# A recommendation tower: pair products in three tiles instead of four, and dots stored by pair

### Which function is being tuned?

```python
e = jnp.stack([tbl_f[ids[:, f]] for f in range(27)], axis=1)      # 512 x 27 x 128
dots = jnp.einsum('bfd,bgd->bfg', e, e)[:, TRIU_I, TRIU_J]        # 512 x 351
h = jnp.concatenate([e.reshape(512, -1), dots, dense_ctx], axis=1)
h = jnp.maximum(h @ W_top1 + b_top1, 0.0)
h = jnp.maximum(h @ W_top2 + b_top2, 0.0)
y = h @ W_top3
```

### Which lines change?

The pairs are numbered by distance: a pair of features is (f, f+d modulo 27), d from 1 to 13, and a tile holds all 13 distances of nine (eight) first features. A pair with f+d over 26 is read as its mirror image across the diagonal, further on in the same row order of the scratch. With that 351 pairs take three tiles instead of 470 places in four, and one tile of first-layer weights fewer is loaded and split. The dots are stored as 27 x 27 rows of 128 samples, so one pair is 512 contiguous bytes; every store writes 32 samples of each row. The loads wait for all four stores. `z` is split in parts of one and two tiles. The 16 dense features lie in two tiles. There are seven places for split features and six for raw weights, the weights come three in a step from the ninth step on, and the one-hot matrices are placed so that weights can follow one by one.

```diff
-W_SLOTS = 5
+W_SLOTS = 6
-SPLIT_SLOTS = 6
+SPLIT_SLOTS = 7
-BLOCKS = ((0, 11), (11, 18), (18, 23), (23, 27))
-NZ = len(BLOCKS)
-AUX = 1 + NDENSE
-ROW0 = (0, 0, 0, AUX)
+FAR = F // 2
+FS = ((0, 9), (9, 18), (18, F - 1))
+NZ = len(FS)
+AUX = 11
+ROW0 = (0, 0, AUX)
+TOP = tuple(a + (e - f) * FAR for a, (f, e) in zip(ROW0, FS))
+DENSE = ((NZ - 1, 1, 0, AUX - 1), (0, TOP[0], AUX - 1, NDENSE))
+HALVES = ((0,), (1, 2))
+LOADS_OF = (1, 3)
-for n_ in range((NA - 3) // 2):
-    more = ((("t", 3 + n_ // 2),) if n_ in (0, 2, 4) else ()) + (("w", 3 + 2 * n_), ("w", 4 + 2 * n_))
+w_ = 3
+for n_ in range(NA // 2):
+    more = ((("t", 3 + n_ // 2),) if n_ in (0, 2, 4) else ()) + tuple(("w", k) for k in range(w_, min(w_ + (2 if n_ < 8 else 3), NA)))
+    w_ += len([x for x in more if x[0] == "w"])
+def place(q):
+    return (q - CHUNKS) % HOT_SLOTS
+def free_after(k):
+    return max(q + 1 for q in range(CHUNKS) if k == W0 or HOT0 + place(q) // 2 == k)
         def ones(q):
-            b = q % HOT_SLOTS
-            return (w_hi, w_lo)[b // 6][:, HOT0 + b % 6, :]
+            b = place(q)
+            return (w_hi, w_lo)[b % 2][:, HOT0 + b // 2, :]
-        def store_dots(queue, r):
-            a, e = BLOCKS[r]
-            queue.dma_start(scratch[r], dots[:, a:e, :].rearrange("p g i -> p (g i)")).then_inc(dots_stored[r], 16)
+        def store_dots(queue, j):
+            dst = bass.AP(tensor=scratch.tensor, offset=j * QUAD, ap=[[P * F, F], [P, F], [1, QUAD]])
+            queue.dma_start(dst, dots[QUAD * j:QUAD * j + F, :, :]).then_inc(dots_stored, 16)
         def load_block(queue, r):
-            a, e = BLOCKS[r]
-            pairs, w = e * (e - a), (e - a) * QUAD
-            src = bass.AP(tensor=scratch[r].tensor, offset=0, ap=[[QUAD, pairs], [QUAD * w, 4], [1, QUAD]])
-            queue.dma_start(z[ROW0[r]:ROW0[r] + pairs, r, :].rearrange("p (j i) -> p j i", j=4),
-                            src).then_inc(z_loaded[r // 2], 16)
+            f, e = FS[r]
+            src = bass.AP(tensor=scratch.tensor, offset=(f * (F + 1) + 1) * P, ap=[[P * (F + 1), e - f], [P, FAR], [1, P]])
+            queue.dma_start(z[ROW0[r]:TOP[r], r, :], src).then_inc(z_loaded[r > 0], 16)
+        def load_far(queue):
+            src = bass.AP(tensor=scratch.tensor, offset=(FAR + 1) * P, ap=[[P * (F + 1), FAR], [1, P]])
+            queue.dma_start(z[TOP[-1]:TOP[-1] + FAR, NZ - 1, :], src).then_inc(z_loaded[1], 16)
...
-                mine = range(NZ) if t < T - 1 else (0, 2)
-                for r in mine:
-                    store_dots(nc.sync, r)
-                for r in mine:
-                    sp.wait_ge(dots_stored[r], 16 * (t + 1))
+                for j in range(4) if t < T - 1 else (0, 1):
+                    store_dots(nc.sync, j)
+                sp.wait_ge(dots_stored, 64 * (t + 1))
+                for r in range(NZ) if t < T - 1 else (0, 1):
                     load_block(nc.sync, r)
+                if t < T - 1:
+                    load_far(nc.sync)
...
-                if SPLITS[i] == ("w", HOT0):
-                    act.wait_ge(ones_used, CHUNKS)
+                kind, k = SPLITS[i]
+                if kind == "w" and HOT0 <= k <= W0:
+                    act.wait_ge(ones_used, free_after(k))
...
-            store_dots(nc.scalar, 1)
+            store_dots(nc.scalar, 2)
             store_dots(nc.scalar, 3)
             act.wait_ge(z_ready, 2 * (T - 1))
-            for r in (1, 3):
-                act.wait_ge(dots_stored[r], 16 * T)
-                load_block(nc.scalar, r)
+            act.wait_ge(dots_stored, 64 * T)
+            load_block(nc.scalar, 2)
+            load_far(nc.scalar)
...
-                v = slice(2 * h, 2 * h + 2)
+                v = slice(HALVES[h][0], HALVES[h][-1] + 1)
                 nc.vector.tensor_copy(z_hi[:, v, :], z[:, v, :]).then_inc(z_hi_ready, 1)
...
-                    for r in (2 * h, 2 * h + 1):
+                    for r in HALVES[h]:
                         for m in range(3):
...
-        [nc.dram_tensor(f"scratch{r}_dram", (P, (e - a) * QUAD), mybir.dt.float32, kind="Internal").ap()
-         for r, (a, e) in enumerate(BLOCKS)],
+        nc.dram_tensor("scratch_dram", (F * F, P), mybir.dt.float32, kind="Internal").ap(),
```

More of the change, by code:

```diff
@@ L63 @@
 DONE = {x: i + 1 for i, x in enumerate(SPLITS)}
-assert all(e * (e - a) + r <= P for (a, e), r in zip(BLOCKS, ROW0))
+assert TOP[0] + NDENSE - AUX + 1 <= P and TOP[1] <= P and TOP[2] + FAR <= P
 def features_summed(n):
     return min(GF * max(n, 1), GF * N - HELD)
+def place(q):
+    return (q - CHUNKS) % HOT_SLOTS
+def free_after(k):
+    return max(q + 1 for q in range(CHUNKS) if k == W0 or HOT0 + place(q) // 2 == k)
 def built(n):
@@ L158, in build @@
         dots_copied = sem("dots_copied")
-        dots_stored = [sem(f"dots_stored{r}") for r in range(NZ)]
+        dots_stored = sem("dots_stored")
         dense_loaded = sem("dense_loaded")
@@ L253, in _ @@
                     sp.wait_ge(z_ready, 2 * t)
-                sp.dma_start(z[1:AUX, NZ - 1, :], dense_t[:, t * P:(t + 1) * P]).then_inc(dense_loaded, 16)
+                for r, row, a, e in DENSE:
+                    sp.dma_start(z[row:row + e - a, r, :], dense_t[a:e, t * P:(t + 1) * P]).then_inc(dense_loaded, 16)
                 sp.wait_ge(dots_copied, 2 * (t + 1))
@@ L257, in _ @@
                     for h in range(2):
-                        sp.wait_ge(z_loaded[h], 32 * t)
-                mine = range(NZ) if t < T - 1 else (0, 2)
-                for r in mine:
-                    store_dots(nc.sync, r)
-                for r in mine:
-                    sp.wait_ge(dots_stored[r], 16 * (t + 1))
+                        sp.wait_ge(z_loaded[h], 16 * LOADS_OF[h] * t)
+                for j in range(4) if t < T - 1 else (0, 1):
+                    store_dots(nc.sync, j)
+                sp.wait_ge(dots_stored, 64 * (t + 1))
+                for r in range(NZ) if t < T - 1 else (0, 1):
                     load_block(nc.sync, r)
+                if t < T - 1:
+                    load_far(nc.sync)
             sp.wait_ge(y_t_ready, 1)
@@ L356, in _ @@
             for h in range(2):
-                act.wait_ge(z_loaded[h], 32 * (T - 1))
-            store_dots(nc.scalar, 1)
+                act.wait_ge(z_loaded[h], 16 * LOADS_OF[h] * (T - 1))
+            store_dots(nc.scalar, 2)
             store_dots(nc.scalar, 3)
             act.wait_ge(z_ready, 2 * (T - 1))
-            for r in (1, 3):
-                act.wait_ge(dots_stored[r], 16 * T)
-                load_block(nc.scalar, r)
+            act.wait_ge(dots_stored, 64 * T)
+            load_block(nc.scalar, 2)
+            load_far(nc.scalar)
             finish_h1(T - 1)
@@ L398, in copy_dots @@
                 if t > 0:
-                    for r in range(NZ):
-                        dve.wait_ge(dots_stored[r], 16 * t)
+                    dve.wait_ge(dots_stored, 64 * t)
                 for h in range(2):
@@ L407, in split_z @@
             def split_z(t, h):
-                dve.wait_ge(z_loaded[h], 32 * (t + 1))
-                if h == 1:
-                    dve.wait_ge(dense_loaded, 16 * (t + 1))
+                dve.wait_ge(z_loaded[h], 16 * LOADS_OF[h] * (t + 1))
+                if h == 0:
+                    dve.wait_ge(dense_loaded, 16 * len(DENSE) * (t + 1))
                 if t > 0:
                     dve.wait_ge(h1_done, 2 * t)
-                v = slice(2 * h, 2 * h + 2)
+                v = slice(HALVES[h][0], HALVES[h][-1] + 1)
                 nc.vector.tensor_copy(z_hi[:, v, :], z[:, v, :]).then_inc(z_hi_ready, 1)
@@ L667 @@
     pair_row[np.triu_indices(F, k=1)] = np.arange(pairs)
+    pair_row = np.maximum(pair_row, pair_row.T).reshape(-1)
     rest = np.full((NZ, P), -1)
-    for r, (a, e) in enumerate(BLOCKS):
-        rest[r, ROW0[r]:ROW0[r] + e * (e - a)] = pair_row[:e, a:e].reshape(-1)
-    rest[NZ - 1, 1:AUX] = pairs + np.arange(NDENSE)
+    for r, (f, e) in enumerate(FS):
+        rest[r, ROW0[r]:TOP[r]] = pair_row[(np.arange(f, e)[:, None] * (F + 1) + np.arange(1, FAR + 1)).reshape(-1)]
+    rest[NZ - 1, TOP[-1]:TOP[-1] + FAR] = pair_row[np.arange(FAR) * (F + 1) + FAR + 1]
+    assert sorted(x for x in rest.reshape(-1) if x >= 0) == list(range(pairs))
+    for r, row, a, e in DENSE:
+        rest[r, row:row + e - a] = pairs + np.arange(a, e)
     rest[NZ - 1, 0] = pairs + NDENSE
```

### What did one profiled run look like?

The page is one execution under the profiler, slowest core; times in us unless marked ns, Lnnn a source line. Parts: engine busy times, 40 slices in busy tenths (PEclk is TensorE's granted clock), DMA queues, the critical chain, the costliest instruction groups (busy, mean ns, idle before and its releaser), DMA issues.

```text
span 193.7 us, 3845 instructions
## 1 busy us (share of the span) xinstructions
PE 152.8 (79%) x1619; PEld 119.7 (62%) x1619; DVE 78.0 (40%) x148; ACT 61.6 (32%) x132; POOL 95.3 (49%) x103
## 2 busy tenths in 40 slices
PE   6998072299969882498996879999684999999774
PEld 4656051266848662377884858888564788878553
DVE  5999060629847640344421223412130225034213
ACT  2642120537369631245312304143120134141020
POOL 4787787627858774553675135666573500000000
PEclk9999759669999998559999699999967599999999
DMA  5973533245849882422521014312111123001500
GB/s 129 338 250 95 162 109 101 74 149 154 232 133 269 262 234 81 112 69 89 124 56 44 14 44 135 81 39 54 41 44 41 30 95 63 2 3 38 111 0 0
DMA packets 19911, 19.86 MB, mean 103 GB/s; under 512 B 10735, under 2 KB 13619, under 8 KB 19894
## 3 DMA queue, kind: packets, MB, share of 16 engines
q1 hardware_dynamic: 15566, 13.01, 22.1%
q0 software_dynamic: 3072, 6.30, 13.0%
q10 hardware_dynamic: 1256, 0.31, 0.7%
HBM read 17.83 MB, written 1.77 MB: 101 GB/s over the span
## 4 chain that ended last, share of the span: by engine, by line
PE 62%; issue 15%; ACT 8%; another core or an unknown queue 6%; DMA 5%; DVE 2%; SPq 0%; ACTq 0%; DVEq 0%
PE h_ps L515 42%; PE dot_ps L546 9%; PE tr_ps L488 6%; ACT w_hi L315 4%; PE h_ps L579 2%; PE dot_ps L500 2%; DMA emb_sm<-tbl_dram 2%; ACT emb_sm L302 2%; DMA z<-scratch_dram 2%; ACT emb_hi L307 1%; DMA scratch_dram<-dots 1%; PE h_ps L568 1%; DVE emb_lo L379 1%; DVE w_lo L394 0%
## 5 line engine op out<-in xcount | busy, mean ns | idle before, releaser
L284 POOL DMA_INDIRECT rows<-tbl_dram,idx x96 | 94.5, 985 | 58.4 <-issue 25.1
L515 PE MATMUL h_ps<-w_hi,emb_hi 128*128 128x512 f32 x108 | 48.0, 444 | 5.6 <-DVE emb_lo L379 4.3
L379 DVE TENSOR_TENSOR emb_lo<-tr_ps,emb_hi 128x384 fp32r<-128x384 f32 x32 | 17.8, 557 | 78.8 <-ACT emb_hi L307 64.9
L302 ACT ACTIVATE emb_sm<-tr_ps 128x384 f32<-128x384 f32 x32 | 17.9, 560 | 93.7 <-PE tr_ps L488 55.6
L515 PE MATMUL h_ps<-w_hi,emb_lo 128*128 128x512 f32 x108 | 44.7, 414 | 0.0
L515 PE MATMUL h_ps<-w_lo,emb_hi 128*128 128x512 f32 x108 | 44.7, 414 | 0.0
L515 PEld LDWEIGHTS h_ps<-w_hi,emb_hi 128*128 128x128 f32 x108 | 22.4, 207 | 11.0 <-DVE emb_lo L379 5.0
L546 PE MATMUL dot_ps<-emb_sm 128*32 128x27 f32 x1024 | 17.1, 205 | 13.8 <-issue 13.3
L546 PEld LDWEIGHTS dot_ps<-emb_sm 128*32 128x32 f32 x1024 | 14.3, 120 | 19.0 <-issue 17.3
L515 PEld LDWEIGHTS h_ps<-w_hi,emb_lo 128*128 128x128 f32 x108 | 21.8, 202 | 5.2
L515 PEld LDWEIGHTS h_ps<-w_lo,emb_hi 128*128 128x128 f32 x108 | 22.3, 206 | 3.9
(11 more groups left out here) (57 smaller groups left out, 118.0 us busy)
## 6 DMA issues: line engine op xcount, KB each, us to landing
w_raw<-w_emb_dram SPq DMA_DIRECT2D x24, 256.0 KB
rows<-tbl_dram,idx POOLq DMA_INDIRECT x96
w_raw<-w_rest_dram SPq DMA_DIRECT2D x4, 256.0 KB
emb_sm<-tbl_dram SPq DMA_DIRECT2D x3, 256.0 KB, 3.5
emb_sm<-w_emb_dram SPq DMA_DIRECT2D x3, 256.0 KB
w_raw<-tbl_dram SPq DMA_DIRECT2D x3, 256.0 KB
scratch_dram<-dots SPq DMA_DIRECT2D x4, 176.0 KB
w_raw<-w_dram SPq DMA_DIRECT2D x2, 256.0 KB
```

Of the source, the lines that this page charges most:

```text
L284: nc.gpsimd.indirect_dma_start(out=rows[:, i % ROW_SLOTS, c, :], out_offset=None, in_=tables[f][:, :], in_offset=bass.IndirectOffsetOnAxis ...
L302: nc.scalar.activation(dst, values(n).rearrange("p f b -> p b f"), ACT.Copy).then_inc(emb_sm_ready, 1)
L379: nc.vector.tensor_tensor(emb_lo[:, n % SPLIT_SLOTS, :, :], values(n), emb_hi[:, n % SPLIT_SLOTS, :, :].bitcast(fp32), ALU.subtract).then_ ...
L515: return nc.tensor.matmul(h1_ps[t % 2][:], lo if m == 2 else hi, (w_lo if m == 1 else w_hi)[:, w, :], start=start and m == 0, stop=stop an ...
```

### How fast was the old version?

| | before |
|---|---|
| time, median of 3 runs (lowest to highest) | 195.5 us (195.33 to 196.48) |
| the profiled execution: its time | 195.52 us |
| its span in the profile | 193.7 us |
| mean granted TensorE clock | 0.903 |
| TensorE busy with products | 152.8 us (79%) |
| VectorE busy | 78.0 us (40%) |
| ScalarE busy | 61.6 us (32%) |
| GpSimd busy | 95.3 us (49%) |
| DMA packets, those under 512 B | 19911, 10735 |

### What did the forecast say?

From about 42 us on, the chain of waits was taken as almost all TensorE. Fewer products and a narrower split against a longer last trip: 195.5 - 2.1 - 0.9 + 1.2 = 193.7 us, range 191.2 to 197.0.

### Faster or slower?

The edit cost 2.9% of the run time.

| | before | after |
|---|---|---|
| time, median of 10 runs each | 195.74 us (193.95 to 197.22) | 201.26 us (199.71 to 204.14) |
| ratio, 95% interval | | 1.0293 (1.0246 to 1.0341) |
| the profiled execution: time, span | 195.52, 193.7 us | 199.75, 197.9 us |
| TensorE busy with products | 152.8 us | 151.3 us |
| DMA packets, those under 512 B | 19911, 10735 | 23143, 14739 |

The change makes the kernel 2.9% slower. The ratio and its interval leave out one run after, the one of 204.14 us, which is in a slower state. The profiled execution after is among the shorter ones of its kernel, so the two profiles differ by 4.2 us of span where the medians differ by 5.5.

A forecast was written before the change was run, and what follows sets the result against it.

The forecast's parts named there:

- the last dots copied: First three sample tiles: nine fewer TensorE products, 2.1 us saved, if their dots return within the four groups left for it.
- their trip: Last trip of the dots, TensorE idle behind it: stores 2 us longer, loads 0.8 us shorter, +1.2 us in all.
- its last step: Last tile, first split of z: half as wide, about 0.2 us less.
- the products with z: Last tile: nine remaining products follow the wait for z, 0.7 us less.
- The stores' part of the trip: Last trip's stores, 4 x 729 pieces of 128 bytes: 2 us longer, part hidden behind issue and latency.
- The loads: Last trip's loads, 351 pieces of 512 bytes instead of 470 x 4 of 128: 0.8 us shorter.
- The condition for the first three tiles: First three tiles: the 2.1 us saving holds if their dots still come back within the four groups left for it.
- The strongest way to slower: Last tile: stores 4 us longer, TensorE's wait past 4 us, then half clock: 198.6 us; slower overall had chance 0.24.
- Weights and slots: Seventh feature place gains nothing; three weights a turn from the ninth turn: zero, uncertainty some 1.5 us.
- twelve products: TensorE products saved by three tiles of pairs: 2.1 us in the first three sample tiles, 0.7 us in the last.

### Why was the prediction wrong?

The prediction was 193.7 us, 0.9% faster, with a range of 191.2 to 197.0. Measured were 201.26 us, 2.9% slower (1.0246 to 1.0341). The main cause is the new stores: each writes 729 pieces of 128 bytes, and the way of the dots through DRAM becomes so long that TensorE waits for it in every tile. With four stores of 27 contiguous rows each in their place and all else as changed, the ratio was 1.0013 (0.9972 to 1.0054); that kernel brings the dots to wrong places of z, so it gives a price and not a solution.

Between the two profiles the 4.2 us add up so: the last dots copied 0.2 us earlier (2.1 were forecast), their trip 3.1 us longer (forecast 1.2), its last step, from the first split of z to the first product, 0.2 shorter (as forecast), the products with z 1.2 longer (forecast 0.7 shorter), the rest 0.3 longer.

- **The stores' part of the trip was mis-sized.** The prediction put the stores at 2 us longer, the loads at 0.8 us shorter, +1.2 us in all. From the copied dots to the first split of z the last trip grew from 5.53 to 8.66 us, +3.1. From the copy to the issue of the load that is waited for it grew from 2.54 to 6.19 us, +3.65 where 2 were put. The price per piece was not too low: 20 ns were estimated from the busy share of the stretch, 15.0 were measured. But the estimate spread the pieces evenly over 16 engines, and 11 packets were in flight on average; and it hid a part of them behind issue and latency, where these came on top. The stores' packets took 3.97 us from first to last instead of 1.40 (+2.6), the first one came 1.46 us behind the copy instead of 0.85 (+0.6; each store's issue took 0.79 us instead of 0.44), and from the last packet to the issue of that load it was 0.76 us instead of 0.28 (+0.5): before, a load waited for its own store alone.
- **The loads got shorter by less, and in their first part only.** Their number of pieces fell from 1880 to 351, and the chain has 2.44 us for them instead of 2.97, 0.5 us less where 0.8 were put. The issues went from 0.39 to 0.74 us each, and the split of the second part of z started 1.04 us behind the first; before it was 0.67, with no wait for a load. With the stores in long rows and the loads read as one ascending run, the number of pieces unchanged, the issues fell to 0.38 us and the ratio from 1.0013 to 0.9930.
- **The condition for the first three tiles failed.** The prediction gave 2.1 us to nine fewer products "if their dots still come back within the four groups". They did not: TensorE waited 2.6 us for z in those tiles, where it had not waited at all, and the last dots were copied at 177.66 us instead of 177.87. From the first tile's copied dots to the last tile's it was 88.7 us instead of 88.3. With long rows in the last tile alone the ratio was 1.0150 (1.0071 to 1.0228): about half of the loss arose there, half in the earlier tiles.
- **The strongest way to slower came true.** It was stated as stores 4 us longer, a wait of over 4 us and half clock behind it, 198.6 us. The stores' part was 3.65 us longer, the wait was 4.18 us, and nine products took 4.22 us instead of 2.08; the time was higher yet, for the waits of the earlier tiles were not in that sum. Not all of these 2.1 us are the clock's: the second part of z was ready only at 188.12 us, and six products at full clock (1.67 us in the run with long rows) would have ended at 189.8 instead of 191.15, so in this profile the lower clock costs about 1.3 us, by this estimate. A run with 13 products in the wait whose result nobody reads had a ratio of 1.0203, but with an interval that overlaps, and its profile, of the slowest of its five executions, still shows the clock falling after three products; how much of the median the clock takes stays open.
- **Weights and slots were worth nothing, as predicted.** With the slots and the two weights in a step put back and all else as changed, the ratio was 1.0295.
- **The three tiles do save time.** With stores in long rows and loads in one run the kernel was 0.7% faster than before (194.12 us; the dots come to wrong places there too), though its trip is still 5.89 us. That is about half of the 2.8 us put on twelve products.

How the 27 partitions come in: in the stores of 27 long rows the most frequent number of packets in flight was 9, in those of 32 rows 16, and pieces of 128 bytes from 32 partitions were through in 2.88 us against 3.97, in spite of more of them (ratio 1.0205 against 1.0293, intervals overlapping). The Trainium skill's page "DMA: Bandwidth & Descriptors" says in its section "Why a DMA increments its semaphore by 16 and not by 1" that a transfer runs on the largest number of engines, up to 16, that divides the slowest dimension of both sides; for 27 that is 9, and the trace agrees for the long rows. With pieces of 128 bytes up to 18 packets are in flight, so there the count cannot be read off in this way. But the two stores of the last tile on each queue also have 18 packets of 4 bytes, nine to a store, with pieces and with long rows alike, and 32 with 32 partitions, 16 to a store, which fits the same count. The Trainium skill's page "DMA: Bandwidth & Descriptors" gives in its section "Specifications" 512 bytes as the least transfer for full rate; the packets agree, with 128 bytes in 15.0 ns (8.5 bytes per ns), 384 in 23.2 (16.6), 512 in 27.0 (19.0) and 3456 in 172.9 (20.0).

Not settled: how the 2.8% that the long rows took away divide between the number of pieces, the issues and the engines. Pieces of 384 bytes, which change the number but not the issues, left 1.6% (1.0082 to 1.0239); their packets took no longer from first to last than the long rows (2.82 and 2.79 us, last tile), so what is left there lies outside that stretch.

### What carries over to other kernels?

When a layout through DRAM is turned so that one side gets long pieces, count the pieces, the issues and the outer dimension of both sides: here the loads lost 1529 pieces for a tile, the stores gained 2404, and both kinds of issue got 0.35 us longer. A round trip behind which an engine waits is priced end to end, from the copy that starts it to the first use, in every tile and not in the last one alone. A trip that shows no wait in the profile before has a slack that ends somewhere: here, from the first tile's copied dots to the last split of its z, 7.02 us passed unseen and 10.75 us did not.

### What was not expected of the hardware?

- The issue of a DMA depends on the pattern more than on the number of pieces: a load of 117 pieces with two steps took 0.74 us, the same pieces in one run 0.38, and before a load of 432 to 504 pieces, with two steps as well, 0.39. Which property of the pattern makes an issue long is not shown.
- The four stores of the last tile leave over two queues, but with the long rows of 27 partitions 9 packets were in flight for 1.32 of the 2.79 us, and never more than 11 on both queues together.
- The length of the wait alone does not tell whether TensorE's clock falls: it stayed at the upper level behind waits of 1.25, 2.02 and 2.13 us, and fell three to five products behind waits of 1.44, 2.81 and 2.97 us, and behind one filled down to 1.21 us.
